# Conditional residual and LoRA on 8 cores: a third x tile loaded in both layouts, gathers and projections reordered

## The diff under test

Tile 5 is no longer turned on TensorE: it too is loaded in both layouts, and its turned form comes ahead of its plain one. GpSimd makes the M of quad 1 before A's first gather, B's second gather goes ahead of A's second, and the M of quad 2 comes before A's last gather. The projection of tile 4 stands between H of quad 1 and its A product. The partial products of quads 2 and 3 exchange their small banks, and one output of quad 3 goes to bank 5. VectorE moves the partial products of quad 2 between the outputs of quad 1. Some waits that others imply are left out.

```diff
--- before.py
+++ after.py
@@ -40,12 +40,13 @@
 LOOKUPS = COND_AT + BATCH
 
 
-TURNED_TILES = TILES - 2
-
-TURNS = [("x", 0), ("x", 1), ("b", 0), ("x", 2), ("x", 3), ("x", 4), ("b", 1), ("x", 5)]
-TURN_BANKS = [(4, 5), (6, 7), (4, 5), (6, 7), (5, 6), (4, 5), (6, 4), (5, 6)]
-
-TURN_AFTER = [(0, 0), (0, 0), (1, 1), (2, 2), (4, 3), (5, 5), (6, 5), (7, 6)]
+TURNED_TILES = TILES - 3
+
+TURNS = [("x", 0), ("x", 1), ("b", 0), ("x", 2), ("x", 3), ("x", 4), ("b", 1)]
+TURN_BANKS = [(4, 5), (6, 7), (4, 5), (6, 7), (5, 6), (4, 5), (6, 4)]
+
+
+TURN_AFTER = [(0, 0), (0, 0), (1, 1), (2, 2), (4, 3), (0, 0), (6, 0)]
 
 WHOLE = (("x", 0), ("x", 1), ("b", 0))
 PARTS_AT, BX_AT, H_AT = 0, 2 * P, 3 * P
@@ -103,11 +104,11 @@
         bank = [ctx.enter_context(nc.psum_tensor(f"bank{k}", [P, BANK], F32)) for k in range(8)]
 
 
-        small = [bank[4], bank[7], bank[7], bank[5]]
+        small = [bank[4], bank[7], bank[5], bank[7]]
 
         def out_bank(q, s, half):
             if q == QUADS - 1:
-                return [[bank[4], bank[6]], [bank[0], bank[7]]][half ^ s][s]
+                return [[bank[4], bank[6]], [bank[0], bank[5]]][half ^ s][s]
             return bank[2 * s + half]
 
 
@@ -183,12 +184,18 @@
             sp.wait_ge(b_asked, 1)
             for u in range(2, TURNED_TILES):
                 sp.dma_start(x_sb[:, u, :], x[u]).then_inc(x_in[u], 16)
-            for u in range(TURNED_TILES, TILES):
+
+            def load_turned(u):
                 at = u - TURNED_TILES
                 sp.dma_start(x_t[:, u, :, :, :].rearrange("p s j c -> p (s j c)"), x_turned[at]).then_inc(
                     x_turned_in[at], 16
                 )
-            for u in range(TURNED_TILES, TILES):
+
+            load_turned(5)
+            sp.dma_start(x_sb[:, 5, :], x[5]).then_inc(x_in[5], 16)
+            load_turned(6)
+            load_turned(7)
+            for u in (6, 7):
                 sp.dma_start(x_sb[:, u, :], x[u]).then_inc(x_in[u], 16)
 
             for q in range(QUADS - 2):
@@ -242,17 +249,19 @@
             pool.wait_ge(rows_b_ready, 1)
             gather(b_raw[:, 0, :], lora_b, B_AT).then_inc(b_in[0], 16)
             nc.gpsimd.memset(asked[:, :], 0.0).then_inc(b_asked, 1)
-            pool.wait_ge(rows_a_ready, 1)
-            gather(a_sb[:, 0, :], lora_a, A_AT).then_inc(a_in[0], 16)
-            gather(a_sb[:, 1, :], lora_a, A_AT + 1).then_inc(a_in[1], 16)
-            gather(b_raw[:, 1, :], lora_b, B_AT + 1).then_inc(b_in[1], 16)
-            gather(a_sb[:, 2, :], lora_a, A_AT + 2).then_inc(a_in[2], 16)
-            gather(a_sb[:, 3, :], lora_a, A_AT + 3).then_inc(a_in[3], 16)
             pool.wait_ge(ident_c_ready, 1)
             pool.wait_ge(places_ready, 1)
             pool.wait_ge(w_in, 16)
-            for q in range(1, QUADS):
-                make_m(q)
+            make_m(1)
+
+            pool.wait_ge(rows_a_ready, 1)
+            gather(a_sb[:, 0, :], lora_a, A_AT).then_inc(a_in[0], 16)
+            gather(b_raw[:, 1, :], lora_b, B_AT + 1).then_inc(b_in[1], 16)
+            gather(a_sb[:, 1, :], lora_a, A_AT + 1).then_inc(a_in[1], 16)
+            gather(a_sb[:, 2, :], lora_a, A_AT + 2).then_inc(a_in[2], 16)
+            make_m(2)
+            gather(a_sb[:, 3, :], lora_a, A_AT + 3).then_inc(a_in[3], 16)
+            make_m(3)
 
         @block.scalar
         def _(act):
@@ -281,7 +290,6 @@
             move_out(0, 1)
             move_turned("x", 4)
             move_turned("b", 1)
-            move_turned("x", 5)
             move_out(1, 0)
             move_out(1, 1)
             move_out(2, 0)
@@ -403,10 +411,9 @@
             move_bx(1)
             move_turned("b", 1)
             move_h(1)
-            move_turned("x", 5)
             move_out(1, 0)
+            move_parts(2)
             move_out(1, 1)
-            move_parts(2)
             move_bx(2)
             move_h(2)
             move_parts(3)
@@ -426,8 +433,9 @@
                     pe.wait_ge(x_in[of], 16)
                 else:
                     pe.wait_ge(b_in[of], 16)
-                if i >= 2:
+                if TURN_AFTER[i][0] > 0:
                     pe.wait_ge(turned_act, TURN_AFTER[i][0])
+                if TURN_AFTER[i][1] > 0:
                     pe.wait_ge(turned_dve, TURN_AFTER[i][1])
                 if TURNS[i] in WHOLE:
                     for j in range(CHUNKS):
@@ -452,18 +460,16 @@
 
             def project(u):
                 q, k = divmod(u, 2)
-                if u < TURNED_TILES:
+                if k == 0 and q % 2 == 0:
+
+                    pe.wait_ge(turned_act, TURNS.index(("b", q // 2)) + 1)
+                    pe.wait_ge(turned_dve, TURNS.index(("b", q // 2)) + 1)
+                elif 1 < u < TURNED_TILES:
                     pe.wait_ge(turned_act, TURNS.index(("x", u)) + 1)
                     pe.wait_ge(turned_dve, TURNS.index(("x", u)) + 1)
-                else:
+                if u >= TURNED_TILES:
+
                     pe.wait_ge(x_turned_in[u - TURNED_TILES], 16)
-                if q == QUADS - 1 and k == 0:
-
-                    pe.wait_ge(turned_act, len(TURNS))
-                    pe.wait_ge(turned_dve, len(TURNS))
-                if k == 0 and q % 2 == 0:
-                    pe.wait_ge(turned_act, TURNS.index(("b", q // 2)) + 1)
-                    pe.wait_ge(turned_dve, TURNS.index(("b", q // 2)) + 1)
                 for j in range(CHUNKS):
                     fold = j % FOLDS
                     done = nc.tensor.matmul(
@@ -505,7 +511,7 @@
             def multiply_x(q, stage):
                 if stage == 0:
 
-                    if q == QUADS - 1:
+                    if 2 * q + 1 >= TURNED_TILES:
                         pe.wait_ge(x_in[2 * q + 1], 16)
 
                     if q == 0:
@@ -585,10 +591,9 @@
             turn("b", 1)
             multiply_x(1, 1)
             apply_m(1)
-            turn("x", 5)
+            project(4)
             add_lora(1)
 
-            project(4)
             project(5)
             multiply_x(2, 0)
             turn_parts(2)
```

More of the change, by code:

```diff
@@ L454, in project @@
                 q, k = divmod(u, 2)
-                if u < TURNED_TILES:
-                    pe.wait_ge(turned_act, TURNS.index(("x", u)) + 1)
-                    pe.wait_ge(turned_dve, TURNS.index(("x", u)) + 1)
-                else:
-                    pe.wait_ge(x_turned_in[u - TURNED_TILES], 16)
-                if q == QUADS - 1 and k == 0:
-                    pe.wait_ge(turned_act, len(TURNS))
-                    pe.wait_ge(turned_dve, len(TURNS))
                 if k == 0 and q % 2 == 0:
@@ L466, in project @@
                     pe.wait_ge(turned_dve, TURNS.index(("b", q // 2)) + 1)
+                elif 1 < u < TURNED_TILES:
+                    pe.wait_ge(turned_act, TURNS.index(("x", u)) + 1)
+                    pe.wait_ge(turned_dve, TURNS.index(("x", u)) + 1)
+                if u >= TURNED_TILES:
+                    pe.wait_ge(x_turned_in[u - TURNED_TILES], 16)
                 for j in range(CHUNKS):
```

## What the kernel has to compute

```python
# x [128, 64, 1024] f32; condition ids in 0..15, adapter ids in 4..50
W = weights[condition]                           # [128, 64, 64]
x = x + jnp.einsum('bct,bcd->bdt', x, W)
B_req, A_req = B[adapter_ids], A[adapter_ids]    # [128, 16, 1024], [128, 1024, 16]
Bx = jnp.einsum('bni,bri->bnr', x, B_req)
x = x + jnp.einsum('bnr,bor->bno', Bx, A_req)    # scaling 1
```

## The kernel as it stood

| what | before |
|---|---|
| median of 3 runs | 47.08 us (46.97 to 47.4) |
| the profiled execution | 45.97 us, span 44.4 us (slowest core), granted clock 0.984 |
| busy: PE, DVE, ACT, POOL | 32.6, 17.0, 10.7, 10.4 us |
| moved by DMA | 11.88 MB, mean 267 GB/s |
| HBM read, written | 7.61 MB, 4.19 MB |
| chain that ended last | PE 51%, issue 16%, DVE 8% |

### Profiler output for the unedited kernel

One profiled execution on the slowest core, in us unless ns is written; L12 is line 12 of the kernel. 1 busy time (PEld: TensorE's weight loads), 2 busy tenths in 40 slices (PEclk: granted clock), 3 DMA queues, 4 the chain that ended last, 5 costly groups with the idle time before them and its releaser, 6 DMA issues.

```text
span 44.4 us, 1162 instructions; the slowest of 8 cores (43.0 to 44.4 us)
## 1 busy us (share of the span) xinstructions
PE 32.6 (73%) x402; PEld 17.0 (38%) x402; DVE 17.0 (38%) x44; ACT 10.7 (24%) x18; POOL 10.4 (23%) x26
## 2 busy tenths in 40 slices
PE   0199980899982779679996399999967999991000
PEld 0252310847302578364542266471644334210000
DVE  0528000057005156336694055668205174366000
ACT  0290000230013504005680031563000045055000
POOL 2401988777996460000000000000000000000000
PEclk9999999999999999999999999999999999999985
DMA  0070899999999999999999899994995007983991
GB/s 0 7 33 0 295 328 203 247 399 384 347 255 332 328 303 369 376 280 229 351 376 321 295 347 387 428 406 196 362 410 210 4 0 264 345 336 114 380 386 65
DMA packets 4005, 11.88 MB, mean 267 GB/s; under 512 B 608, under 2 KB 608, under 8 KB 4000
## 3 DMA queue, kind: packets, MB, share of 16 engines
q1 hardware_dynamic: 3104, 9.19, 60.3%
q0 software_dynamic: 608, 2.10, 14.8%
q10 hardware_dynamic: 288, 0.52, 3.1%
HBM read 7.61 MB, written 4.19 MB: 266 GB/s over the span
## 4 chain that ended last, share of the span: by engine, by line
PE 51%; issue 16%; DVE 8%; another core or an unknown queue 5%; DVEq 4%; DMA 4%; ACT 1%; ACTq 0%
PE bank L522 14%; PE bank L469 11%; PE bank L547 10%; PE bank L445 8%; PE bank L481 4%; DMA ids<-lookups 4%; DVEq L351 3%; DVE x_t L343 3%; PE bank L496 3%; DVE result L384 2%; PE bank L435 1%; ACT b_t L263 1%; DVE ident_r L329 1%; DVE bx L375 1%
## 5 line engine op out<-in xcount | busy, mean ns | idle before, releaser
L522 PE MATMUL bank<-x_sb,weights 64*64 64x512 f32 x64 | 8.5, 610 | 0.0
L558 PE MATMUL bank<-ident 128*128 128x512 f32 (+1 forms) x10 | 6.0, 743 | 2.0 <-POOL ident L217 2.0
L263 ACT COPY x_t<-bank 128x512 f32<-128x512 f32 x6 | 3.5, 586 | 15.0 <-PE bank L445 5.8
L270 ACT COPY result<-bank 128x512 f32<-128x512 f32 x8 | 4.5, 587 | 9.3 <-PE bank L547 7.8
L384 DVE COPY result<-bank 128x512 f32<-128x512 f32 x8 | 5.4, 688 | 3.3 <-PE bank L547 2.9
L343 DVE COPY x_t<-bank 128x512 f32<-128x512 f32 x6 | 4.1, 690 | 3.7 <-remote 2.4
L469 PE MATMUL bank<-x_t,b_t 128*32 128x128 f32 x128 | 5.1, 277 | 0.5 <-issue 0.5
L547 PE MATMUL bank<-a_sb,h_t 32*128 32x512 f32 x32 | 4.6, 637 | 0.3 <-issue 0.3
L469 PEld LDWEIGHTS bank<-x_t,b_t 128*32 128x32 f32 x128 | 3.3, 109 | 2.6 <-issue 2.4
L558 PEld LDWEIGHTS bank<-ident 128*128 128x128 f32 x10 | 2.4, 258 | 4.5 <-issue 4.5
L223 POOL DMA_INDIRECT a_sb<-lora_a,rows x4 | 3.8, 945 | 1.0 <-issue 1.0
(11 more groups left out here) (32 smaller groups left out, 18.0 us busy)
## 6 DMA issues: line engine op xcount, KB each, us to landing
x_sb<-x SPq DMA_DIRECT2D x8, 512.0 KB, 15.7
out<-result SPq DMA_DIRECT2D x4, 512.0 KB, 5.9
out<-result SPq DMA_DIRECT2D x6, 256.0 KB, 2.5
x_t<-x_turned SPq DMA_DIRECT2D x2, 512.0 KB, 18.6
out<-result ACTq DMA_DIRECT2D x2, 256.0 KB, 2.7
m_table<-cond_w SPq DMA_DIRECT2D x1, 256.0 KB
a_sb<-lora_a,rows POOLq DMA_INDIRECT x4, 12.5
b_raw<-lora_b,rows POOLq DMA_INDIRECT x2, 11.4
```

Of the source, the lines that this page charges most:

```text
L263: nc.scalar.copy(turned_to(i, 0), turned_from(i, 0)).then_inc(turned_act, 1)
L270: nc.scalar.copy(result[:, 2 * q, columns(half)], out_bank(q, 0, half)[:, :]).then_inc(out_act, 1)
L522: done = nc.tensor.matmul(out_bank(q, s, half)[ROWS[k], :], weights[ROWS[s], q, k, :], x_sb[ROWS[s], 2 * q + k, columns(half)], start=not ...
L558: nc.tensor.matmul(bank[3][:, 0 : times * P], ident[:, :], ident[:, :].unsqueeze(1).to_broadcast([P, times, P]), start=True, stop=True,)
```

## Forecast, written ahead of the run

The prediction took TensorE, from 16 us on, as the chain that ends last. Its sum was 47.08 - 0.2 (tile 4's projection) - 0.1 (dropped waits and copies) - 0.2 (B's first gather) = 46.6 us, range 45.7 to 47.8.

## Timing with the edit

The kernel now needs 5.9% more time.

The change made the kernel slower: 49.08 us (48.74 to 50.71, 6 runs) against 47.02 us (46.12 to 47.4, 6 runs); the ratio is 1.0589, interval 1.0489 to 1.0688. The profiled execution took 48.74 us, span 47.1 us on its slowest core. The medians are of all runs, while the ratio compares two runs of each kernel (means 48.94 and 46.22 us), leaving out those in which one die's cores ran longer at a lower clock or that took over 1.5% more than the fastest. With the gathers late one die (cores 0 to 3) was well behind the other in most executions, and in the two that the ratio uses (48.9 and 48.97 us) the slowest core was again on it, at 47.3 us.

A forecast was written before the change was run, and what follows sets the result against it.

The forecast's parts named there:

- The projection of tile 4 in the slot of tile 5's turn: TensorE before the second A product: turn of 0.71 us goes, next product waits for VectorE's output copy; gain some 0.2 us.
- 0.2 us from there and 0.1 us from dropped waits and copies: TensorE's slot gives 0.2 us; dropped waits, shorter instruction stream, one copy less on ScalarE and VectorE maybe 0.1 us more.
- Slack of 1.6 us for the last x tiles: Input loads: the extra 0.5 MB delays the last x tiles by 1.6 us, and they have that much slack.
- A's first gather, asked for at 10.8 us: GpSimd's gather, asked for at 10.8 instead of 5.7, lands at 16 to 19 us, its latency being mostly queueing.
- queueing behind x: Gathers' landing: most of their 10.0 to 12.5 us was put down to queueing behind each other and behind x.
- 20.3 us the time at which the gather was needed: First A product on TensorE: A's first gather needed at 20.3 us, after its forecast landing at 16 to 19.
- The other side: First A lands at 20.8 to 21.8 us, TensorE stalls 0.5 to 1.5 us, kernel 47.8 us; slower by over 1%: 0.24.
- B's first gather sooner by some tenths: Start of the chain: B's first gather may land a little sooner, worth up to 0.5 us, counted as 0.2.

## Looking back

### Why the prediction was wrong

**What happened.** The main cause is GpSimd's new order. With that order put back and all else of the change kept, the kernel took 46.8 us (before: 46.1); with that order alone in the old kernel, 49.4 us or more in every run. The new order asks for five gathers (A's four and B's second) at 11.5 to 19 us instead of 5.6 to 11 us, and costs in three ways.

1. While gathers are asked for one after another, hand-offs between engines stall for 1 to 3 us on the four cores of one die. The trace before had this too, at 10 to 13 us (its slowest core: both copies of tile 1 wait until 13.2 us for products through at 11.3), but B's first gather was on its way then, and TensorE had waited for that much anyway. Moved to 14 to 18 us it falls where the chain has begun: in the kernel after TensorE waited up to 2.5 us for the copy of B's turn, and on the slowest core 2.8 us for the last packets of B's first gather. With only A's first gather back in front, so that no late gather was waited for, the kernel still took 48.4 us (one run, before: 46.1). With the five gathers replaced by plain loads of the same size, about as late, the stall was gone, and the ratio fell from 1.059 to 1.028 (1.036 with the loads issued by ScalarE). So of the 5.9 points some 2.3 to 3.1 are the requests by index at that hour and the others the rest; the ratios are of different chips and each is good to 1 point only.
2. A's first gather lands at 19 to 21 us, and on the die that is not held up the product wants it at 18.9 to 19.6: 0.9 to 1.6 us of wait there.
3. TensorE's clock. After either wait the granted clock stood at 0.50 for 3.4 to 6.8 us (five of eight cores in the trace after, none in the one before); products in them take up to twice as long, 2.09 us for an A product instead of 1.14. The fall has no price of its own from a run: three idle products in front of the first A product made the kernel slower (52.3 us), because on the held-up die there was no second wait for them to fill and they put the A product off by 1.5 to 2.9 us. The Trainium skill, "TensorE: Matmul & The Clock Gate", "Part 1: The HAM clock gate", says that the clock gate follows how busy the engine has been; the rows agree in that the low level stood behind a wait each time, but not every wait brought it: three cores waited 1.3 to 1.6 us for A and kept the full clock.

**Point by point.**

- *The projection of tile 4 in the slot of tile 5's turn gives only 0.2 us, since the next product waits for an output copy.* The mechanism held: the product behind the second A product waited 0.36 us for VectorE's copy on every core, so of the 0.71 us of the turned tile not much could come back.
- *0.2 us from there and 0.1 us from dropped waits and copies.* Not measured by themselves, and too high in sum: with the gathers back the kernel was about 0.7 us slower than before, not 0.3 faster. TensorE stops at two places of its program with nothing to wait for, and goes on 0.7 to 1.6 us after a 16 KB packet of the instruction queue has ended; that it waits for these instructions is inferred from that. Before, this took 0.82 and 0.75 us on average, a term that the forecast did not have; with the third tile loaded twice and the gathers back, 1.42 and 0.37. The sum is 0.2 us more, so this is not the whole of the 0.7 us. On three cores the longer first wait was followed by half the clock, on none in the trace before. The Trainium skill, "Runtime: NRT & Kernel Launch", section "Instruction fetch mechanics", says that instructions are fetched in 16 KiB blocks by a DMA queue of the sequencer and that the cost of a crossing is mostly hidden. The size agrees with the packets here; hidden the cost was not, at 0.82 and 0.75 us.
- *Slack of 1.6 us for the last x tiles.* Held: no core waited for x6, x7 or a turned tile.
- *A's first gather, asked for at 10.8 us, lands at 16 to 19 us, since its latency is mostly queueing.* This is the step that failed. It was asked for at 11.5 to 12.7 us: the M ahead of it starts only at 9.3 to 10.5 and takes 2 us with its register loads. And the latency hardly fell: on die 1 it took 7.9 to 8.7 us with nothing ahead in its queue, where it had taken 8.5 to 9.4 with B's first gather ahead (the five cores whose landing marks are complete). Queueing behind the other gathers was thus about 0.4 us of it on average, not the greater part, and the gather landed at 19.2 to 20.9 us. Whether the rest is queueing behind x, which the forecast named as well, was not tested. Nor was 20.3 us the time at which the gather was needed: that was the slowest core's, while the others of the kernel before had their first A product from 18.4 us on. The Trainium skill, "DMA: Bandwidth & Descriptors", section "Anatomy of one DMA — SWDGE (gpsimd) path", gives about 2.0 us plus the bytes at 436 GB/s, which makes 2.6 us for 256 KB, an estimate; here it was three times that, beside some 4 MB of x still to come in another queue.
- *The other side: the first A at 20.8 to 21.8 us, 0.5 to 1.5 us of stall, 47.8 us.* The mechanism came, and at its size (landing 19.2 to 20.9, wait 0.9 to 1.6 us). It was given about one chance in four, and its price lacked the stall on one die and the clock, which put 49.08 us outside the range of 45.7 to 47.8. That price was also counted from 20.3 us and from a latency of 10 us; both were too high and cancel in part, so that the size of the stall came out right partly by luck.
- *B's first gather sooner by some tenths.* It did not show: B's first turn began at 12.5 to 16.6 us after and at 12.5 to 14.2 before, and on the slowest core the gather landed at 16.3 us, where it had been 12.9.

**What stays open.** What the stall on one die is: the trace shows late hand-offs with releaser "remote" (one that it does not tell), on one core late packets of a gather, and of the landing marks in that stretch a part is missing there. It came in all six profiles whose kernels gather A's four and B's two by index, on one die, and in neither of the two that gather only B's first. The profile after is not of one of the two executions that the ratio uses, so its stall cannot be told to be theirs; that those too had cores 0, 1 and 3 at 46.8 to 47.3 us, and that the plain loads removed both, is what speaks for it. Also open are how much the lower clock cost, and how the last 0.7 us divide.

### What to carry to other kernels

A load's latency is not to be put down to the queue ahead of it until some row shows it with nothing ahead; take the shortest issue-to-landing time of the trace as what a later request will need, and move a request only if its user has that much slack. Before putting work in front of a request, ask also what else the requests disturb and what lies beside them in time: a stall that hides behind a wait now is paid in full once it is moved. A wait on TensorE may also be followed by the lower clock: with plain loads one core waited 1.47 us for A and then had 6.8 us at 0.50 of full speed. What that added was not measured by itself.

### What the runs showed of the hardware

- A gather of 256 KB by index took 7.9 to 8.7 us from issue to landing with nothing ahead in its queue, beside some 4 MB of loads still to come in another. A plain load of the same size on ScalarE's own queue, issued at 10.2 to 13.1 us, took 7.4 to 9.0.
- GpSimd spent 0.95 us on each request by index and 0.55 us on a plain one.
- A group of gathers by index went with 1 to 3 us in which semaphore hand-offs on the four cores of one die came late, in all six profiles with such a group; GpSimd itself kept its pace of 1.2 us a gather. On one core the queue of an earlier gather brought one packet in 1.5 us of that stretch and its last packets behind it. With plain loads in place of the group there was no such stretch, in two profiles.
- TensorE stopped for up to 2.4 us at two places of its program while the DMA engines were full, and went on some 0.7 to 1.6 us after a 16 KB packet of the instruction queue had ended.
